# Input projections ahead of the output projection at a unit's end, and wider gaps in the later preparation

### What does this kernel compute?

```python
xi, z = xz[..., :D_INNER], xz[..., D_INNER:]             # xz = x @ in_proj_W.T, D_INNER = 256
xc = silu(causal_depthwise_conv(xi) + conv_b)
dbl = xc @ x_proj_W.T
dt = softplus(dbl[..., :DT_RANK] @ dt_proj_W.T + dt_proj_b)
Bs, Cs = dbl[..., DT_RANK:DT_RANK + 16], dbl[..., DT_RANK + 16:]
h = h * exp(dt_t * A) + (dt_t * x_t) * B_t               # over 1024 positions
y_t = sum over 16 states of h * C_t
y = (y + xc * D) * silu(z)
return y @ out_proj_W.T
```

### What does the change do?

The preparation begins in slot 6 of a unit instead of 11. Its four input projections and their copies take slots 6 to 9, the output projection moves from slot 7 to slot 10 and its addition from slot 9 to slot 11 (for the last unit of an image both stay where they were). The projections then wait for the last use of PB by the preparation before (`prep_abs`), and the output projection waits for the last copy of z. The later stages get more slots between them, and the copy of c_stage goes behind that of r_sb.

```diff
 def prep_pe(pe, k, between=True):
             if k:
-                pe.wait_ge(S("scan_out"), k)
+                pe.wait_ge(S("prep_abs"), DT_T * k)
             nc.tensor.matmul(PB[:], w_conv[:, 0:128], st[:, i, half(hf)], start=True, stop=True).then_inc(S("prep_in"), 1)
...
-            yield 6
+            yield 7
             pe.wait_ge(S("prep_z_raw"), DT_T * k + 2)
+            if k:
+                pe.wait_ge(S("scan_out"), k)
             pe.wait_ge(S("prep_xc"), k + 1)
...
-            yield 9
+            yield 10
...
-            yield 10
+            yield 11
 def prep_act(act, k, between=True):
             for t in range(DT_T):
-                yield 1 + t
+                yield t
                 if k and t == 0:
-                    act.wait_ge(S("scan_yz"), k)
+                    act.wait_ge(S("scan_y_left"), k)
...
             for t in range(DT_T):
-                yield 3 + t
+                yield 2 + t
+                if k and t == 0:
+                    act.wait_ge(S("scan_yz"), k)
...
-            yield 5
+            yield 4
...
-            yield 7
+            yield 8
             act.wait_ge(S("prep_bc"), k + 1)
             nc.scalar.copy(bc_s[:, half(hf)], PB[0:C, :])
-            if k:
-                act.wait_ge(S("c_rows"), 16 * k)
-            nc.scalar.copy(c_stage[:], PB[0:2 * DS, :]).then_inc(S("prep_c"), 1)
             if k:
                 act.wait_ge(S("prep_lost"), k)
                 act.wait_ge(S("scan_proj"), k)
             nc.scalar.copy(r_sb, PB[C:C + DT_RANK, :]).then_inc(S("prep_r_kept"), 1)
-            yield 9
+            if k:
+                act.wait_ge(S("c_rows"), 16 * k)
+            nc.scalar.copy(c_stage[:], PB[0:2 * DS, :]).then_inc(S("prep_c"), 1)
+            yield 10
 def prep_dve(dve, k, between=True):
-            yield 8
+            yield 9
             dve.wait_ge(S("prep_r_kept"), k + 1)
+            dve.wait_ge(S("prep_c"), k + 1)
...
-            yield 10
+            yield 12
...
-            yield 13
+            yield 16
 def prep_pool(pool, k, between=True):
-            yield 14
+            yield 17
...
-            yield 15
+            yield 19
...
-            yield 17
+            yield 21
 def prep_sync(sp, k, between=True):
-            yield 8
+            yield 9
 def scan_pe_out(pe, k):
             pe.wait_ge(S("scan_yz"), k + 1)
-            pe.wait_ge(S("prep_abs"), DT_T * (k + 1))
+            if k == UNITS - 1:
+                pe.wait_ge(S("prep_abs"), DT_T * UNITS)
+            else:
+                pe.wait_ge(S("prep_z_raw"), DT_T * (k + 2))
-        Y_LAG, SKIP_LAG, GATE_LAG, OUT_LAG, KEEP_LAG = 2, 3, 3, 4, 5
+        Y_LAG, SKIP_LAG, GATE_LAG, OUT_LAG, KEEP_LAG = 2, 3, 3, 6, 6
+        LAST_OUT_LAG, LAST_KEEP_LAG = 4, 5
 def scan_pe(pe, slot):
             if slot % 2 == 0:
                 if n + BC_AHEAD < STEPS:
                     scan_pe_bc(pe, n + BC_AHEAD)
+                m = n - OUT_LAG
+                if 0 <= m < STEPS - 1 and m % DS == DS - 1:
+                    scan_pe_out(pe, m // DS)
             else:
                 if 0 <= n - Y_LAG < STEPS:
                     scan_pe_y(pe, n - Y_LAG)
-                if unit_end(n, OUT_LAG) is not None:
-                    scan_pe_out(pe, unit_end(n, OUT_LAG))
+                if n - LAST_OUT_LAG == STEPS - 1:
+                    scan_pe_out(pe, UNITS - 1)
...
-        PREP_AT = 2 * KEEP_LAG + 1
-        SLOTS = 2 * (STEPS + KEEP_LAG)
+        PREP_AT = 6
+        SLOTS = 2 * (STEPS + LAST_KEEP_LAG)
```

More of the change, by code:

```diff
@@ L840, in scan_dve_keep, with unit_end @@
             nc.vector.tensor_tensor(ym[rows, half(hf)], ym[rows, half(hf)], PB[rows, :], ALU.add).then_inc(S("scan_out"), 1)
-        Y_LAG, SKIP_LAG, GATE_LAG, OUT_LAG, KEEP_LAG = 2, 3, 3, 4, 5
+        Y_LAG, SKIP_LAG, GATE_LAG, OUT_LAG, KEEP_LAG = 2, 3, 3, 6, 6
+        LAST_OUT_LAG, LAST_KEEP_LAG = 4, 5
         BC_AHEAD, DA_AHEAD = 1, 2
-        def unit_end(n, lag):
+        def unit_end(n, lag, last=None):
+            if n - (last or lag) == STEPS - 1:
+                return UNITS - 1
             m = n - lag
-            return m // DS if m >= 0 and m % DS == DS - 1 else None
+            return m // DS if 0 <= m < STEPS - 1 and m % DS == DS - 1 else None
         def scan_pe(pe, slot):
@@ L879, in scan_dve @@
                     scan_dve_states(dve, n)
-                if unit_end(n, KEEP_LAG) is not None:
-                    scan_dve_keep(dve, unit_end(n, KEEP_LAG))
+                if unit_end(n, KEEP_LAG, LAST_KEEP_LAG) is not None:
+                    scan_dve_keep(dve, unit_end(n, KEEP_LAG, LAST_KEEP_LAG))
         def scan_gp(pool, slot):
```

### Where does the old version spend its time?

One profiled execution on the slowest core, in us unless ns is written; L12 is line 12 of the kernel. 1 busy time (PEld: TensorE's weight loads), 2 busy tenths in 40 slices (PEclk: granted clock), 3 DMA queues, 4 the chain that ended last, 5 costly groups with the idle time before them and its releaser, 6 DMA issues. The chain is left out here.

```text
span 17470.4 us, 145820 instructions
## 1 busy us (share of the span) xinstructions
PE 13460.8 (77%) x45110; PEld 5717.1 (33%) x45110; DVE 13773.8 (79%) x16228; ACT 9138.4 (52%) x14169; POOL 10818.9 (62%) x6179
## 2 busy tenths in 40 slices
PE   6777777777777777877777777778777778777786
PEld 3333233333333332333333333323333333333332
DVE  4788877888777888778887778887788877888875
ACT  4455555555555555555555555555555555555553
POOL 3666655666656666556666566665566665666655
PEclk8888888888888888888888888888888888888887
DMA  1121111212111211112121112111121211122111
GB/s 52 61 68 64 63 63 55 70 62 70 62 61 61 69 63 64 63 55 69 63 68 63 62 60 68 64 64 63 56 69 63 69 62 61 60 69 64 62 63 48
DMA packets 393263, 1100.01 MB, mean 63 GB/s; under 512 B 59507, under 2 KB 116597, under 8 KB 392231
## 3 DMA queue, kind: packets, MB, share of 16 engines
q1 hardware_dynamic: 392361, 1089.18, 19.2%
HBM read 930.35 MB, written 46.33 MB: 56 GB/s over the span
## 5 line engine op out<-in xcount | busy, mean ns | idle before, releaser
L814 POOL TENSOR_TENSOR hs<-hs,cc 128x1024 f32<-128x1024 f32 x3072 | 7276.5, 2370 | 3336.8 <-DVE hs L801 3212.9
L760 PE MATMUL PY<-hs,ident 128*128 128x512 f32 x12288 | 7008.0, 700 | 638.0 <-POOL hs L814 528.7
L778 ACT ACTIVATE da<-dt,neg_a 128x512 f32<-128x512 f32 x6144 | 4077.9, 713 | 5363.9 <-DVE hs L801 4514.7
L760 PEld LDWEIGHTS PY<-hs,ident 128*128 128x128 f32 x12288 | 2650.5, 222 | 3606.1 <-issue 2564.8
L788 DVE TENSOR_TENSOR PD<-u,PBB 128x512 f32<-128x512 f32 x3072 | 2126.4, 692 | 1082.8 <-PE PBB L750 925.9
L750 PE MATMUL PBB<-bc_s,sel 96*128 96x512 bf16 x3072 | 1308.5, 428 | 1476.0 <-DVE hs L801 1268.0
L789 DVE TENSOR_TENSOR PBB<-u,PBB 128x512 f32<-128x512 f32 x3072 | 2114.4, 688 | 4.7 <-issue 4.4
L810 POOL COPY carry<-hs 128x2 f32<-128x2 f32 x1536 | 337.3, 220 | 2822.2 <-DVE hs L801 2822.1
L801 DVE TENSOR_TENSOR_SCAN hs<-da,carry,PD 128x512 f32<-128x512 f32 x1536 | 1956.1, 1273 | 2.9
L801 DVE TENSOR_TENSOR_SCAN hs<-da,carry,PBB 128x512 f32<-128x512 f32 x1536 | 1926.6, 1254 | 0.0
L801 DVE TENSOR_TENSOR_SCAN hs<-da,PD 128x512 f32<-128x512 f32 x1536 | 1860.0, 1211 | 7.8 <-ACT da L778 5.1
(11 more groups left out here) (214 smaller groups left out, 16642.2 us busy)
## 6 DMA issues: line engine op xcount, KB each, us to landing
cc<-c_rows SPq DMA_DIRECT2D x1536, 512.0 KB, 3.7
work<-f_rows SPq DMA_DIRECT2D x396, 256.0 KB, 4.0
work<-xp SPq DMA_DIRECT2D x396, 54.0 KB, 1.9
f_rows<-work SPq DMA_DIRECT2D x33, 416.0 KB
st<-xn SPq DMA_DIRECT2D x99, 128.0 KB, 2.4
x_back<-x_kept SPq DMA_DIRECT2D x33, 384.0 KB, 4.1
f_rows<-work SPq DMA_DIRECT2D x33, 384.0 KB
sq<-zc SPq DMA_DIRECT2D x396, 32.0 KB, 1.9
```

Of the source, the lines that this page charges most:

```text
L760: ins = nc.tensor.matmul(PY[:, t, :], ident[:], hs[:, n % NH, t, :], start=(s == 0), stop=(s == DS - 1))
L778: ins = nc.scalar.activation(da[:, n % NS, t, :], dt[:, t, half(hf)], ACT.Exp, scale=neg_a[:, t, s:s + 1])
L814: nc.gpsimd.tensor_tensor(hs[:, n % NH], hs[:, n % NH], cc[:, q % NC, n % PER].unsqueeze(1).broadcast_to([128, DT_T, HALF]), ALU.mult).the ...
```

### How long did it take before?

| | |
|---|---|
| time, median of 3 runs | 17483.38 us (17481.4 to 17488.91) |
| profiled execution | 17472.17 us, its span 17470.4 us |
| mean granted TensorE clock | 0.864 |
| PE busy | 13460.8 us (77%) |
| DVE busy | 13773.8 us (79%) |
| POOL busy | 10818.9 us (62%) |
| ACT busy | 9138.4 us (52%) |

### What did the forecast say?

No engine is full; a scan step's ring through PE, DVE and POOL, in fixed-order programs, bounds the loop. Of 802 us of DVE waits a little under half is gained: 17483 - 350 = 17133 us, range 16830 to 17430.

### What happened to the run time?

About level: a run takes 0.27% more time than it did.

The changed kernel takes 17526.3 us (median of 10 runs, 17509.57 to 17533.58) against 17482.2 us for the kernel before in the same runs (10 runs, 17460.56 to 17488.91). The ratio is 1.0027, with a 95% interval of 1.0017 to 1.0037: it is slower by 44 us, where 350 us of gain had been forecast.

What follows compares the result with a forecast made beforehand.

Steps and rivals of the forecast that it cites:

- the 354.8 us ahead of the addition into ym: On DVE, the addition in slot 9 waits 354.8 us in all; counted among the waits that DVE can lose.
- no work is added or removed: Whole kernel: the change adds and removes no work, while DVE can lose 802 us of waits.
- The gate no longer holds PE: Output projection on PE, slot 7, waits 510.7 us for POOL's gate; three slots with input projections now go between.
- PE waits less for the copies of the projections: ACT's copies of the input projections come one slot ahead, so PE's 213.7 + 102.0 us behind them should shrink.
- The wait ahead of the logarithm's step goes: On DVE, four slots instead of one behind ACT's logarithm chain, so its 355.8 us of wait should go.
- The wait for u: On DVE: u is done one slot earlier, which takes away 91.3 us of wait.
- The difference behind ScalarE's copy keeps its 334.8 us: On DVE, the difference for B's low parts stays one slot behind its copy, so its 334.8 us mostly stay.
- The way to the other side: Side work meets preparation in other slots, ACT late for DVE: 192 units lose 1 us each, 17675 us; slower 0.11.
- A little under half of the 802 us would be gained, 350 us: DVE's waits of 354.8 + 355.8 + 91.3 = 802 us; about 350 us gained, as the ring's next wait grows.

### Why was the prediction wrong?

The prediction was 17133 us, in a range of 16830 to 17430; the measured time is 17526.3 us, slower by 0.27% than before.

The main cause is on ScalarE. The change moved the Silu block of the preparation (table load, two Silus, table load, 4.6 us) from slot 16 to slot 10 of each unit. There it stands ahead of the Gelu stage of the attention block's MLP in unit 1, and ahead of that block's group norm in unit 0. PE's waits behind these two grew from 43.5 + 32.4 to 217.3 + 272.1 us, and the scan stands behind PE. With the Silu block alone moved one slot later, behind both stages, the changed kernel took 17199.58 us, 327 us less, and was 1.6% faster than the kernel before (ratio 0.9839). All of that gain lies in units 0 and 1, the two where the order on ScalarE changed. The second cause is on VectorE. Two preparation instructions (the difference for B's low parts and the step of the logarithm) now run beside GpSimd's multiplications and wait for them: their busy time rose from 410.3 to 761.0 us. With these two alone moved to odd slots, the kernel took 17337.91 us, 188 us less. With both moves it took 16853.77 us, 634 us under the kernel before (ratio 0.9637), at nearly the same granted clock (0.863 and 0.864). That is 158 us more than the two moves give one by one; a part of it lies in unit 3, and the rest stays open.

Two steps of the prediction failed. It took the 354.8 us ahead of the addition into ym as a wait that would go, and it held the engines' work fixed ("no work is added or removed") while the instructions moved beside others.

Point by point:

- **The gate no longer holds PE: right.** PE's wait for it fell from 510.7 to 125.3 us, and what is left stands at the last unit of an image, whose projection was not moved. (The gate is in slot 5 and the projection in slot 10; the prediction's three slots between them are those that were added, one to four.)
- **PE waits less for the copies of the projections: right, in part.** 213.7 + 102.0 us became 97.5 + 17.4 us, and 70.3 us at the output projection, which now waits for the last copy of z.
- **The wait ahead of the logarithm's step goes: right, with a part of it paid back.** It fell from 355.8 to 8.8 us, but the instruction itself grew by 131.6 us in all (1445 to 2127 ns in the mean). The two steps of a unit where it stood and now stands (slots 22 to 25) became shorter by 9.3 us per image together (mean of 31 images), so this part of the change did gain. The wait for u fell from 91.3 to 20.1 us, as forecast.
- **The wait ahead of the addition into ym goes: wrong.** It doubled, 354.8 to 727.0 us, of which unit 1 has 13.17 x 32 = 421 us. The steps where the addition stood and now stands (slots 8 to 11) became longer by 9.5 us per image together. But its place is not its cause: with the addition one slot later, that wait fell by 482.6 us, the next wait for the broadcast rose by 411.4 us, and the time moved by 7 us. The prediction took waits from a sum by line and asked how far each stands behind its producer in slots; what the engine of the producer has to do in those slots was not asked. The Silu block is not all of it either: with it alone moved, this wait was still 565.4 us, and with both moves the slots 8 to 11 were still longer than before, by 3.9 us per image. So these 354.8 us were not seen as a gain in any run, and why the rest stays is open.
- **The difference behind ScalarE's copy keeps its 334.8 us: off.** It fell to 101.7 + 72.5 = 174.2 us.
- **"No work is added or removed": wrong in its use.** VectorE's instructions were the same 16228, but its busy time rose by 382.4 us, 350.7 of them in the two instructions beside GpSimd. The sum counted busy time as fixed and only the waits as free to move.
- **The way to the other side was of the right kind and the wrong mechanism.** It said that the side work would meet the preparation in other slots, and put the loss on ScalarE's exponentials coming late. VectorE waited 3.8 us in all for them (5.1 before). What the side work met was the Silu block, and PE carried the loss. It also put the loss on all 192 units, where the Silu block's stood in two units of each image. This side had been given a chance of 0.11.
- **A little under half of the 802 us would be gained, 350 us: not borne out.** Nothing was gained as the change stood. With both moves 634 us were, more than the sum had, but not from the waits that it named alone: slots 8 to 15 were still longer by 10.9 us per image, slots 16 to 21 shorter by 9.5, and slots 22 to 25, where the logarithm's step stood and its wait went, shorter by 21.6.

### What carries over to other kernels?

When a fixed program is moved by some slots, list for each engine what else stands in the new slots, and look for long blocks without a gap (here a table load, two Silus and a table load on ScalarE) that come to stand ahead of work on which PE waits. A wait by line names the place where a delay shows: before spacing the two instructions, see in the timeline what the producer's engine did, or the wait moves to the next instruction. And count an instruction of VectorE with two operands in SBUF as longer where GpSimd works at the same time; moving two of them by one slot was worth 188 us here.

### What did the runs show of the hardware beyond that?

The hold goes both ways. With the two instructions in odd slots, in unit 3, where GpSimd also works for the involution (start, us, instruction):

```profile
9002.13 1.81 POOL L963 TENSOR_TENSOR zc<-zc,xg 128x768 f32<-128x768 f32 x1
...
9003.34 1.68 DVE L700 SCALAR_TENSOR_TENSOR dtm<-dtw,dtm 128x1024 f32<-128x1024 f32 x1
...
9003.89 3.35 POOL L822 TENSOR_TENSOR hs<-hs,cc 128x1024 f32<-128x1024 f32 x1
```

L700 runs from 9003.34 to 9005.02, and GpSimd's L822, 2.35 us elsewhere, begins at 9003.89 and takes 3.35 us, 1.0 us more; L700's own 1.68 us are more than its 1.2 us because L963 was still running until 9003.94. GpSimd's busy time rose from 10722.8 to 10894.5 us with that edit, while VectorE's fell by 190.5. A table load of ScalarE took 1.28 us in every row shown (1283 ns in the mean of the 293 at L303). The Trainium skill's page "ScalarE activation tables: per-element evaluation and per-set limits", section "What a function is on this engine", puts two functions of different sets one load of 1283 ns apart; the trace agrees.
